# Graph attention on one core: SyncE's order of stack loads and shift rows, the order of the first tops and k rows, and 30 instead of 27 mask additions per graph on GpSimd

## The edit

Four edits. SyncE: where c = 0, head 0's stack is issued as soon as `part3` is ready, then the shift rows, then the residual, then the other three heads; in the other chunks the shift rows come ahead of the residual. At the start the third adjacency load goes ahead of all q rows and the fourth behind them, the first 12 tops are tiles 0, 1, 2 of each head, and `spare_pieces` follow tops 9 to 14 instead of 7, 8 and 10 to 13. ScalarE issues head 0's k rows from parts one and two before it waits for part three; GpSimd waits for part three before its first mask. `POOL_STEPS` becomes a tuple per place in the graph, with 9, 11 and 10 steps instead of 9 in each.

```diff
-    POOL_STEPS = (0, 2, 4, 6, 8, 12, 14, 20, 22)
+    POOL_STEPS = ((0, 2, 4, 6, 8, 12, 14, 20, 22), (0, 2, 4, 6, 8, 10, 12, 15, 18, 20, 22),
+                  (0, 2, 4, 6, 8, 10, 12, 15, 20, 22))
...
-        early_tops = [t * HEADS + h for h in range(HEADS) for t in range(2)] + list(range(2 * HEADS, CT * HEADS))
-        spare_pieces = {7: ("x_t", 0), 8: ("x_t", 1), 10: ("q_k", (0, 0)), 11: ("q_k", (0, 1)), 12: ("q_k", (1, 0)),
-                        13: ("q_k", (1, 1))}
+        early_tops = [t * HEADS + h for h in range(HEADS) for t in range(3)] + list(range(3 * HEADS, CT * HEADS))
+        spare_pieces = {9: ("x_t", 0), 10: ("x_t", 1), 11: ("q_k", (0, 0)), 12: ("q_k", (0, 1)), 13: ("q_k", (1, 0)),
+                        14: ("q_k", (1, 1))}
...
             load_x(1)
+            load_adj(0, 2)
             sp.wait_ge(part1_ready, 2)
             for h in range(HEADS):
-                if h >= 2:
-                    load_adj(0, h)
                 for n in range(6):
...
                     load_q_rows(sp, 0, h, n)
+            load_adj(0, CT - 1)
...
+                if stacks:
+
+                    sp.wait_ge(part3_ready, g + 3)
+                    load_stacks(sp, g + 1, (0,))
+                if k + 1 < CHUNKS:
+                    load_shifts(k + 1)
                 load_residual(k)
                 if stacks:
-
-                    sp.wait_ge(part3_ready, g + 3)
-                    load_stacks(sp, g + 1, (0, 1))
-                if k + 1 < CHUNKS:
-                    load_shifts(k + 1)
-                if stacks:
-                    load_stacks(sp, g + 1, (2, 3))
+                    load_stacks(sp, g + 1, (1, 2, 3))
...
             gp.wait_ge(padded, 3)
+
+            gp.wait_ge(part3_ready, 2)
...
-            act.wait_ge(part3_ready, 2)
-            for n in range(6):
+            for n in sorted(range(6), key=lambda n: parts_of_k[n]):
+                if parts_of_k[n] == 2:
+                    act.wait_ge(part3_ready, 2)
                 load_k_rows(act, 0, 0, n)
```

More of the change, by code:

```diff
@@ L232, in pool_adds @@
         def pool_adds(k, u):
-            return len(POOL_STEPS) * k + sum(at <= u for at in POOL_STEPS)
+            return (sum(len(POOL_STEPS[i % CPG]) for i in range(k)) + sum(at <= u for at in POOL_STEPS[k % CPG])
+                    if k >= 0 else 0)
         def leaky_of(g):
@@ L486, in _ @@
                 for u in range(STEPS):
-                    if u in POOL_STEPS:
+                    if u in POOL_STEPS[k % CPG]:
                         add_mask(k, u)
@@ L531, in exp_pair @@
                     act.wait_ge(*leaky_of(STEPS * k + u))
-                if 2 * mt in POOL_STEPS or 2 * mt + 1 in POOL_STEPS:
+                if 2 * mt in POOL_STEPS[k % CPG] or 2 * mt + 1 in POOL_STEPS[k % CPG]:
                     act.wait_ge(mask_added, pool_adds(k, 2 * mt + 1))
@@ L899, in _ @@
                         into = scores[0:rows, g % 2, j, 0:n]
-                        if u not in POOL_STEPS:
+                        if u not in POOL_STEPS[c]:
                             pe.matmul(into, eye_b[0:rows, 0:rows], mask_t[0:rows, k % 2, mt, 0:n],
@@ L903, in _ @@
                         last = pe.matmul(into, k_stack[:, p, h, m0:m0 + rows], q_stack[:, p, h, n0:n0 + n],
-                                         start=u in POOL_STEPS, stop=True, skip_group_check=True)
+                                         start=u in POOL_STEPS[c], stop=True, skip_group_check=True)
                     last.then_inc(scores_full, 1)
```

## What the kernel has to compute

```python
feats   = einsum('bnf,hfo->bhno', h, kernel)
f_self  = einsum('bnf,hfd->hbnd', h, attention_kernel)
f_other = einsum('bnf,hfd->hbdn', h, attention_kernel_2)
scores  = einsum('hbnd,hbdm->hbnm', f_self, f_other)
masked  = a_h * scores;  masked = where(masked >= 0, masked, 0.2 * masked) / 4
masked += where(a_h == 0, -1e9, 0)
attn    = softmax(masked, -1) * where(a_h == 0, 0, 1)
out     = layernorm(x + relu(attn @ feats + bias))
```

## The kernel as it stood

| | us |
|---|---|
| median of 3 runs | 1215.17 (1214.96 to 1216.49) |
| the profiled execution | 1215.1 |
| its span | 1213.4 |
| PE busy | 1068.9 (88%) |
| ACT busy | 1065.0 (88%) |
| DVE busy | 807.4 (67%) |
| POOL busy | 808.9 (67%) |

### Profiler output for the unedited kernel

How to read it: one execution, slowest core, us unless ns; L and a number is a source line. 1 busy time by engine, 2 the same in 40 slices (tenths; PEclk the granted TensorE clock), 3 DMA queues, 4 the chain that set the end, 5 groups by cost and what they waited for, 6 DMA issues and landing times.

```text
span 1213.4 us, 17299 instructions
## 1 busy us (share of the span) xinstructions
PE 1068.9 (88%) x5824; PEld 350.7 (29%) x5824; DVE 807.4 (67%) x1876; ACT 1065.0 (88%) x914; POOL 808.9 (67%) x702
## 2 busy tenths in 40 slices
PE   3688998989989899898999899898998989999974
PEld 2222333223323233223332233222332333332211
DVE  4767687666677676775876668767667757777501
ACT  2178999989989799898998899998998989999995
POOL 4373675955867748666768667596586775776565
PEclk9989999989999899999999999999999999999998
DMA  6692641636625455436445274163653453631200
GB/s 181 180 270 56 177 109 50 161 76 181 151 46 141 91 146 155 112 89 133 121 124 158 60 198 112 47 164 74 180 152 52 139 100 121 156 58 28 41 5 13
DMA packets 216744, 139.83 MB, mean 115 GB/s; under 512 B 197360, under 2 KB 198512, under 8 KB 216656
## 3 DMA queue, kind: packets, MB, share of 16 engines
q1 hardware_dynamic: 214112, 137.44, 45.2%
q10 hardware_dynamic: 2544, 1.29, 0.5%
HBM read 78.28 MB, written 3.07 MB: 67 GB/s over the span
## 4 chain that ended last, share of the span: by engine, by line
PE 45%; DVE 18%; issue 15%; ACT 10%; POOL 10%; ACTq 2%; DMA 1%; DVEq 0%; POOLq 0%
PE turn L801 14%; PE attended L828 11%; DVE masked_out L622 11%; PE scores L903 10%; ACT exps L586 7%; PE scores L901 6%; POOL exps L410 5%; DVE masked_out L631 2%; ACT exps L534 2%; POOL mask L403 2%; POOL normed L472 1%; ACTq L249 1%; DVE masked_out L609 1%; PE turn L769 1%; PE turn L761 1%
## 5 line engine op out<-in xcount | busy, mean ns | idle before, releaser
L410 POOL TENSOR_TENSOR exps<-exps,mask_t 128x1024 f32<-128x1024 f32 (+3 forms) x216 | 451.2, 2089 | 322.1 <-ACT exps L586 316.2
L586 ACT ACTIVATE exps<-scores 128x1024 f32<-128x1024 f32 (+3 forms) x576 | 560.8, 1024 | 87.7 <-PE scores L903 85.6
L622 DVE CUSTOM_DVE_ANT_0 masked_out<-turn,mask 128x1024 bf16<-128x1024 f32 (+1 forms) x368 | 449.6, 1222 | 166.0 <-PE turn L801 154.0
L534 ACT ACTIVATE exps<-exps 128x2048 f32<-128x2048 f32 (+3 forms) x288 | 546.1, 1897 | 3.7 <-POOL exps L410 1.0
L903 PE MATMUL scores<-q_stack,k_stack 108*128 108x512 bf16 (+3 forms) x1152 | 402.3, 380 | 38.5 <-issue 23.8
L801 PE MATMUL turn<-k_stack,q_stack 96*128 96x512 bf16 (+1 forms) x1128 | 367.4, 387 | 55.4 <-DVE halves L622 29.3
L828 PE MATMUL attended<-exps,values 128*32 128x512 f32 (+3 forms) x2304 | 303.3, 599 | 2.9 <-ACT exps L534 2.9
L631 DVE CUSTOM_DVE_ANT_0 masked_out<-turn,mask 128x476 bf16<-128x476 f32 (+1 forms) x368 | 238.7, 649 | 82.7 <-PE turn L801 79.7
L901 PE MATMUL scores<-mask_t,eye_b 128*128 128x512 bf16 (+1 forms) x720 | 274.1, 381 | 6.3 <-ACT exps L586 5.5
L801 PEld LDWEIGHTS turn<-k_stack,q_stack 96*128 96x128 bf16 (+1 forms) x1128 | 92.3, 100 | 364.8 <-DVE halves L622 153.9
L903 PEld LDWEIGHTS scores<-q_stack,k_stack 108*128 108x128 bf16 (+1 forms) x1152 | 110.1, 101 | 182.3 <-issue 47.5
(11 more groups left out here) (82 smaller groups left out, 380.5 us busy)
## 6 DMA issues: line engine op xcount, KB each, us to landing
adj_in<-in_adj_dram SPq DMA_DIRECT2D x88, 750.0 KB, 5.8
q_stack<-part SPq DMA_DIRECT2D x192, 46.9 KB, 2.1
k_stack<-part SPq DMA_DIRECT2D x168, 46.9 KB, 2.1
adj_in<-in_adj_dram SPq DMA_DIRECT2D x8, 468.8 KB
x_in<-in_x_dram SPq DMA_DIRECT2D x8, 352.0 KB
residual<-in_x_dram SPq DMA_DIRECT2D x16, 128.0 KB
out_dram<-normed SPq DMA_DIRECT2D x16, 128.0 KB
mask_t<-mask SPq DMA_TRANSPOSE x96, 4.2
```

The lines of the kernel that those rows point to most:

```text
L410: gp.tensor_tensor(exps[m, g % EXPS, :, 0:n], exps[m, g % EXPS, :, 0:n], mask_t[m, k % 2, mt, 0:n].rearrange("m (a n) -> m a n", a=1).to_b ...
L534: act.activation(both, both, ACT.Exp, scale=SCALE).then_inc(probs_ready, 1)
L586: act.activation(exps[m, g % EXPS, :, 0:width(k)], scores[m, g % 2, :, 0:width(k)], ACT.Prelu, alpha=SLOPE).then_inc(leaky_by_act, 1)
L622: ve.tensor_tensor_reduce(out=masked_out[n, 0, 0:2 * CHUNK], in0=wide[n, :, :].rearrange("n b m -> n (b m)"), in1=mask[n, k % 2, t, 0:2 * ...
```

## Timing with the edit

Change in run time: -2.8%.

The kernel after takes 1182.4 us (median of 4 runs, 1178.09 to 1184.41), before 1215.4 us beside it: ratio 0.972, 95% interval 0.969 to 0.975. The forecast was 1177 with a range from 1171 to 1189, so the time lies in the range and 5.4 us above the forecast. The profiled execution is the slowest of the four, 1184.41 us with a span of 1182.7, 30.7 us less than before.

The account below looks back on a forecast made before the run. ACT bounds the kernel, and its idle time can be won. 1215.1 - 29.8 (boundary) + 1.5 (GpSimd) + 0 (masks) - 9.2 (start) = 1177.6, less 0.6 late in c = 1: 1177 us, range 1171 to 1189.

Parts of the forecast that it names:

- the boundary term: From c = 0 to c = 1: ACT's gaps before both ReLUs go, 29.8 us gained, less 1.5 for GpSimd.
- Half of GpSimd's loss: c = 1 chunks: GpSimd's 3.74 us cadence against ACT's 3.61 loses up to 3.0 us; 1.5 taken.
- the start, -9.2: Before the first ReLU: earlier first top, 3.4 us, plus DVE's waits for stacks gone, 5.8 us; bounds 5 and 10.
- So it comes near 21.0: 3.4 us gained: Start: head 0's k rows issued earlier bring the first top from 24.43 to near 21.0, 3.4 us gained.
- rival (a): Start gives nothing: third load ahead of q rows in SP's queue delays their landing; 1187 us, chance 0.10.
- I take the 6.0 us of DVE's waits as gone but for 0.2: Start: DVE's waits among the tops, from stacks that come too late, vanish; 5.8 us gained.
- masks, 0: More additions on GpSimd, fewer PE matmuls: 0 us, between a gain of 3 and a loss of 3.
- The forecast's extra 0.6: Late in c = 1 chunks: 0.6 us of the possible gain from PE's saved matmuls.
- (b): Boundary: GpSimd's norm or DVE's tops replace the wait, a third of the gaps' gain stays; 1196 us, chance 0.08.
- (c): Boundary: split or shift rows come late for another reason and the gaps stay; 1206 us, chance 0.04.
- (d): c = 1 and c = 2 chunks: `make_shift` behind the moved addition stalls PE, 80 us; 1257 us, chance 0.04.
- Rival (e): Start: DVE's own-head rows copy waits for three masks, first top at 22.2, 1.2 us lost; 1178 us, chance 0.09.

Follow-up runs that it names:

- the fastest kernel tried: Kernel after with third adjacency load behind head 1's q rows, PE kept busy by unread matmuls, old nine mask steps: 1174.41 us, ratio 0.965.
- The two kernels with steady clock: Kernel after with third load behind head 1's q rows and PE kept busy: new mask steps 1175.55 us, old nine 1174.41 us.
- The 26 matmuls and the pairs between the tops: Kernel after with unread matmuls on PE, 26 ahead of the first top and two behind each of the first nine: 1177.34 us, ratio 0.968.
- the first of the last two kernels: Kernel after with third adjacency load behind head 1's q rows and PE kept busy by unread matmuls, new mask steps kept: 1175.55 us, ratio 0.966.

## Afterwards

### Why the forecast held, and where it was wrong

**Right: the boundary's mechanism.** SP's queue held the shift rows, and with one head ahead of them they go out at once; the six gaps of 20.6 us went (21.3 measured in c = 0) and so did the second ReLU's (10.7 in pair 0 for 9.2). The run with this part alone shows that nothing else of the change was needed.

**Undersized: the boundary term**, -29.8 + 1.5. "The work of pair 5 (the values) gives ACT a pause anyway" took that pause as fixed. It shrank by 0.81 us in each chunk, 4.8 in six, as PE's product there no longer came late against ACT. Half of GpSimd's loss, 1.5, was taken of up to 3.0; 1.6 came.

**Wrong: the start, -9.2**, in both of its steps. "So it comes near 21.0: 3.4 us gained" failed because of the edit beside it: the third load was costed as "there when GpSimd has two masks done", with no price for what shares the DMA engines with it. It was rival (a)'s mechanism, and the start's lower bound of 5 named it too. The trace of before already had the price: the rows issued from 21 to 34 us, beside the loads, landed after a median of 5.2 us on both queues, against 2.4 to 2.5 for those ahead of them. (a) placed the delay in SP's queue; it hit ACT's queue as well. The Trainium skill states on the page "DMA: Bandwidth & Descriptors", section "Issuing engines are not separate DMA queues", that DMAs started by different engines run on the same 16 DMA engines and interleave. The landing of ACT's k rows, 6.1 us against 2.3 without the load, agrees.

"I take the 6.0 us of DVE's waits as gone but for 0.2" failed because a wait took the place of the one removed. The stacks no longer held DVE, but PE at 1.2 GHz did, for 1.21 + 1.21 + 1.21 + 1.63 us at the end. The clock of PE was read for the boundary and not for the start, where tops and spare pieces must fit between DVE's 1.64 us steps. With the same start and 2.4 GHz from 43.6 on, 3.8 us were gained up to chunk 1 (113.5 against 117.3). Even the fastest kernel tried gained 64.66 - 58.24 = 6.4 us at the start, not 9.2.

**Right in size: masks, 0.** The two kernels with steady clock differ by 1.1 us, inside the ends of -3 and 3. The reason was incomplete. The matmuls saved in pair 5 went into PE's wait for DVE's maximum (0.79 us in after, 0.35 with the old steps), so the gain of 0.4 us appears in chunk 1 alone, where PE does not wait there. The forecast's extra 0.6 did not come in the others (late in the chunk, pairs 6 to 11 take 22.1 us with either steps), and a fall of the clock in pair 5, which the forecast did not have, cost 0.7 us in chunk 16 of after.

**Rivals (b), (c) and (d)** did not come about: the norm ahead of chunk 7's first addition leaves no stall (its first two pairs take 3.61 and 3.82 us), SP is not late, and no c = 1 or c = 2 chunk got slower. **Rival (e)** asked for DVE's copy behind three masks; the opposite happened. The copy started 0.2 us before the first mask, ran its usual 3.28 us, and the mask took 4.36 us instead of 1.44, ending 1.3 us after the copy. The Trainium skill states on the page "SBUF — State Buffer", section "SBUF: two separate sides", that the ports which DVE and GpSimd share are an exclusive lock: who starts first holds them for the whole instruction. The rows agree with that. Nothing waited for that mask.

That 1177 is near 1182.4 is partly luck, as the misses cancel: in the profiled execution 12.6 us were lost at the start and in chunk 0 and 6.1 won at the boundary. Rival (a)'s 1187, in which the start gives nothing, lies no further off.

### What to carry to other kernels

Where a queue issues many small DMAs and one that the next stage waits for, look up when that one's data are ready and let only what fits ahead of it go first. Before a large load is moved ahead of small ones, price it by how the small ones land beside it, on every queue. Where PE has to keep a pace through a stage with waits, read its clock there first: the same start gained 3.8 us where the clock rose and lost 0.9 or 3.4 where it did not.

### What the runs showed of the hardware

- A 750 KB load stretched the landing of 47 KB row DMAs from 2.3 to 6 us, on the queue that issued it and on the other.
- PE stayed at 1.2 GHz for 54.6 us in the start of after although it was busy for 14.4 of 15 us within it; in an execution of the same start, with step 10 on PE later on, the clock rose at 43.6 us, and in the traces of before and of each part alone at 43.4 to 45.1. What decides between the two is open. The 26 matmuls and the pairs between the tops gave 2.4 GHz from 28.0 in the profiled execution and took the two groups out of the times.
- The clock fell for 3.4 us in pair 5 of one or two c = 1 chunks in five of the six traces where GpSimd has step 10 of c = 1 (chunk 16 of after, 7 of the mask steps alone, 4 and 10 with the load behind head 0's rows, 4 with PE kept busy, 13 and 19 of the first of the last two kernels), and in none of the six where PE has it. Each fall cost 0.7 to 0.9 us in that pair. In chunks 4 to 19 PE idles 0.8 to 1.0 us ahead of its product for the values in that pair where step 10 is GpSimd's, and 0.35 to 0.56 where it is not. Why the fall comes in some chunks only is open.
